# Gated halves summed in four pieces on TensorE, logits one step later, transfers reordered, projections column-tiled

## The edit

`combine` no longer reads sums made by GpSimd: TensorE adds even and odd halves itself, in four groups of four column tiles instead of two, accumulated in one PSUM bank. The groups stand at the steps g = 1, 2, 3 and 4 of the softmax stage, where both stood at g = 4. Seconds 13 and 14 are computed at g = 0 and 15 at g = 1, where it was one at each of g = 0, 1, 2. The logits go from step 12 and `u_bank` to step 13 and `g_bank`. The projections of t, q and k are four column tiles each. One dependent step in the split of the maxima is gone. The attention blocks beside the first gelu steps are divided 4, 2, 2 instead of 3, 3, 2. SyncE places the maxima before it restacks t, and restacks q at the start of the softmax stage instead of the end of the gelu stage. GpSimd splits t, q and k without additions between them.

```diff
-ATTEND_AT = {0: (0, 1, 2), 1: (3, 4, 5), 2: (6, 7)}
+ATTEND_AT = {0: (0, 1, 2, 3), 1: (4, 5), 2: (6, 7)}
-MAX0, LOGITS = 11, 12
+MAX0, LOGITS = 11, 13
+SECONDS_AT = {0: (13, 14), 1: (15,)}
-         "logits": U, ...
+         "logits": G, ...
@@ SyncE, softmax_phase
                 place_max(1, p)
                 if more:
+                    restack_q(1 - p)
                     restack_k(1 - p)
@@ SyncE, gelu_phase
+                place_max(0, p)
                 if early:
                     wait(sp, ring_full, ring_s.now)
                     restack_t(1 - p)
-                place_max(0, p)
-                if early:
-                    restack_q(1 - p)
@@ GpSimd
-            def add_halves(j):
-                pool.wait_ge(g_free, uses.full(("sec", 2 * j + 1)))
-                nc.gpsimd.tensor_tensor(gated[:, 2 * j, :], gated[:, 2 * j, :], gated[:, 2 * j + 1, :],
-                                        ALU.add).then_inc(halves_added, 1)
...
                 if early:
                     power()
-                for j in range(FH - 2):
-                    add_halves(j)
-                    if early and j == 2:
-                        split_t()
-                    if early and j == 3:
-                        split_q()
-                    if early and j == 4:
-                        split_k()
+                    split_t()
+                    split_q()
+                    split_k()
@@ VectorE, take_mT
                 link(nc.vector.tensor_copy(parts[:, 0, :], src))
-                link(nc.vector.tensor_tensor(m_tmp[:, :], src, parts[:, 0, :], ALU.subtract))
-                nc.vector.tensor_copy(parts[:, 1, :], m_tmp[:, :]).then_inc(free[at], 1)
+                nc.vector.tensor_tensor(parts[:, 1, :], src, parts[:, 0, :], ALU.subtract)
+                nc.vector.tensor_tensor(m_tmp[:, :], src, parts[:, 0, :], ALU.subtract).then_inc(free[at], 1)
@@ TensorE, project
-                mm(banks[at][:, :], weight[:, :], xnT[:, :], start=True, stop=True).then_inc(full[at], 1)
+                for q in range(4):
+                    cols = slice(32 * q, 32 * (q + 1))
+                    ins = mm(banks[at][cols, :], weight[:, cols], xnT[:, :], start=True, stop=True)
+                ins.then_inc(full[at], 1)
@@ TensorE, combine
-            def combine():
-                claim("comb")
-                for group in range(2):
-                    pe.wait_ge(halves_added, added_s.up(FH // 2))
-                    for q in range(4):
-                        ins = mm(c_bank[32 * q:32 * (q + 1), :], head_sum[:, group, :], gated[:, 8 * group + 2 * q, :],
-                                 start=(group == 0), stop=(group == 1), skip_group_check=True)
-                ins.then_inc(c_full, 1)
+            def combine(group):
+                if group == 0:
+                    claim("comb")
+                if group == 3:
+                    pe.wait_ge(g_free, uses.full(("sec", PAIRS - 1)))
+                for q in range(4):
+                    ins = mm(c_bank[32 * q:32 * (q + 1), :], head_sum[:, group // 2, :],
+                             gated[:, 8 * (group // 2) + 2 * q + group % 2, :],
+                             start=(group == 0), stop=(group == 3), skip_group_check=True)
+                if group == 3:
+                    ins.then_inc(c_full, 1)
@@ TensorE, softmax_phase
-                    if g < LAG:
-                        second(PAIRS - LAG + g)
+                    for n in SECONDS_AT.get(g, ()):
+                        second(n)
+                    if g in (1, 2):
+                        combine(g - 1)
+                    if g == 3:
+                        pe.wait_ge(u_free, uses.full(("sec", PAIRS - 2)))
+                        combine(2)
                     if g == 4:
-                        combine()
+                        combine(3)
                         pe.wait_ge(prob_ready, prob_s.at(8))
                     if g >= 4:
                         attend(0, [2 * (g - 4), 2 * (g - 4) + 1])
```

More of the change, by code:

```diff
@@ L85 @@
 TURN_XN, PROJ_T, PROJ_Q, PROJ_K = 7, 8, 9, 10
-MAX0, LOGITS = 11, 12
+MAX0, LOGITS = 11, 13
+SECONDS_AT = {0: (13, 14), 1: (15,)}
 S, C, U, G = range(4)
 PLACE = {"o0": U, "o1": G, "values": U, "back": G, "out": U, "xn": G, "t": U, "q": G, "k": U, "max0": G,
-         "logits": U, "max1": S, "att0": U, "att1": G, "comb": C, "gates0": S, "gates1": C}
+         "logits": G, "max1": S, "att0": U, "att1": G, "comb": C, "gates0": S, "gates1": C}
 def place(use):
@@ L276, in program @@
         hid_ready, prob_ready = sem("hid_ready"), sem("prob_ready")
-        halves_added = sem("halves_added")
         residual_ready, y_out = sem("residual_ready"), sem("y_out")
@@ L451, in split_k @@
                 split(k32[:, :], k_parts, k_split)
-            def add_halves(j):
-                pool.wait_ge(g_free, uses.full(("sec", 2 * j + 1)))
-                nc.gpsimd.tensor_tensor(gated[:, 2 * j, :], gated[:, 2 * j, :], gated[:, 2 * j + 1, :],
-                                        ALU.add).then_inc(halves_added, 1)
             def softmax_phase(more):
                 uses.phase(uses_of_softmax(more))
-                add_halves(FH - 2)
-                add_halves(FH - 1)
                 pool.wait_ge(xr_in, xr_s.up(16))
@@ L513, in gate_exp @@
             def gate_exp(logits_free):
-                act.wait_ge(u_free, logits_free)
+                act.wait_ge(g_free, logits_free)
                 nc.scalar.activation(pz[:, :], z[:, :], ACT.Exp).then_inc(pz_ready, 1)
@@ L625, in take_logits @@
             def take_logits():
-                dve.wait_ge(u_full, uses.full("logits"))
-                zp = u_bank[:, :].rearrange("p (r e) -> p r e", r=R)
+                dve.wait_ge(g_full, uses.full("logits"))
+                zp = g_bank[:, :].rearrange("p (r e) -> p r e", r=R)
                 link(nc.vector.tensor_reduce(per_head(0, False), zp, AX.X, ALU.max))
-                nc.vector.tensor_tensor(by_expert(z), zp, per_head(0), ALU.subtract).then_inc(u_free, 1)
+                nc.vector.tensor_tensor(by_expert(z), zp, per_head(0), ALU.subtract).then_inc(g_free, 1)
             def keep_first(one, n):
@@ L740, in softmax_phase @@
                 if more:
-                    dve.wait_ge(u_free, z_made)
+                    dve.wait_ge(g_free, z_made)
                     route_first()
@@ L800, in prologue @@
                 take_logits()
-                dve.wait_ge(u_free, uses.full("logits"))
+                dve.wait_ge(g_free, uses.full("logits"))
                 dve.wait_ge(rows_in, 16)
@@ L825, in _ @@
             mm = nc.tensor.matmul
-            xn_s, gate_s, hid_s, prob_s, added_s, t_in_s, q_in_s, k_in_s, m_in_s = (Count() for _ in range(9))
+            xn_s, gate_s, hid_s, prob_s, t_in_s, q_in_s, k_in_s, m_in_s = (Count() for _ in range(8))
             uses = Uses()
@@ L850, in logits @@
                 for j in range(NT):
-                    ins = mm(u_bank[:, j * P:(j + 1) * P], t32[:, j * P:(j + 1) * P], emb_sb[:, :], start=True, stop=True)
-                ins.then_inc(u_full, 1)
+                    ins = mm(g_bank[:, j * P:(j + 1) * P], t32[:, j * P:(j + 1) * P], emb_sb[:, :], start=True, stop=True)
+                ins.then_inc(g_full, 1)
             def turn_gates():
```

## The computation

```python
xn = layernorm(x)                                   # x: (16, 512, 128)
# attention: blocks of 64; block 0 sees all keys, the others their own block and its neighbours
q, k, v = xn @ Wq + bq, xn @ Wk + bk, xn @ Wv + bv
att = softmax(q_block . k_window / sqrt(8)) @ v_window
# experts: t has 8 heads of 16 per token
t = (xn @ Wm + bm).reshape(-1, 16)
w = softmax(t @ expert_emb)                         # 16 logits
top2 = top_k(w, 2)
hmid = gelu(einsum('td,edi->tei', t, W1) + b1)      # (tokens*heads, 16 experts, 64)
eo = einsum('tei,eio->teo', hmid, W2) + b2
comb = sum over top2 of eo * w
x + (att @ Wo + bo) + (comb @ Wo' + bo')
```

## Baseline

| | before |
|---|---|
| time, median of 3 runs | 1167.74 us (1167.57 to 1172.51) |
| the profiled execution | 1167.34 us |
| its span | 1165.2 us |
| mean granted TensorE clock | 0.964 |
| TensorE busy | 1021.5 us (88%) |
| VectorE busy | 904.0 us (78%) |
| ScalarE busy | 796.0 us (68%) |
| GpSimd busy | 457.1 us (39%) |
| of this, adding the halves (L456, x128) | 174.6 us |
| chain that ended last | PE 63%, DVE 19%, ACT 14%, issue 2% |

### Profiler output for the unedited kernel

One profiled execution on the slowest core, in us unless ns is written; L12 is line 12 of the kernel. 1 busy time (PEld: TensorE's weight loads), 2 busy tenths in 40 slices (PEclk: granted clock), 3 DMA queues, 4 the chain that ended last, 5 costly groups with the idle time before them and its releaser, 6 DMA issues.

```text
span 1165.2 us, 41157 instructions
## 1 busy us (share of the span) xinstructions
PE 1021.5 (88%) x17952; PEld 493.6 (42%) x17952; DVE 904.0 (78%) x1760; ACT 796.0 (68%) x882; POOL 457.1 (39%) x411
## 2 busy tenths in 40 slices
PE   2498989889898998989899898998989899898996
PEld 1134435354443544435354443534435344443534
DVE  8788797787788778787777788877787787788771
ACT  0368676676867668676675867667666675867683
POOL 4454251624426253351624426262351624416121
PEclk9699999999999999999999999999989999999999
DMA  1763747456284554647456274653637456274530
GB/s 58 144 126 84 149 96 134 89 107 124 69 161 81 118 102 98 140 82 134 89 107 124 71 161 85 124 110 81 137 81 145 79 111 120 69 155 77 107 72 21
DMA packets 114172, 122.96 MB, mean 106 GB/s; under 512 B 19053, under 2 KB 80877, under 8 KB 113886
## 3 DMA queue, kind: packets, MB, share of 16 engines
q1 hardware_dynamic: 113994, 120.33, 51.6%
HBM read 10.24 MB, written 4.19 MB: 12 GB/s over the span
## 4 chain that ended last, share of the span: by engine, by line
PE 63%; DVE 19%; ACT 14%; issue 2%; SPq 1%; POOL 0%; DMA 0%; ACTq 0%; DVEq 0%
PE ring L906 15%; ACT arena L535 10%; PE u_bank L918 9%; PE g_bank L918 8%; DVE mx L682 7%; PE s_bank L884 5%; PE g_bank L957 4%; PE ring L941 4%; PE c_bank L928 4%; PE u_bank L957 3%; PE u_bank L845 3%; DVE gated L705 3%; DVE v_dg L672 2%; ACT L535 2%; DVE xn L607 2%
## 5 line engine op out<-in xcount | busy, mean ns | idle before, releaser
L550 ACT ACTIVATE arena<-ring 128x1024 f32<-128x1024 f32 x512 | 498.0, 1021 | 281.1 <-PE ring L906 281.0
L456 POOL TENSOR_TENSOR gated<-gated 128x512 f32<-128x512 f32 x128 | 174.6, 1364 | 498.0 <-DVE gated L705 496.8
L906 PE MATMUL ring<-t_st,w_st 99*32 99x512 bf16 x4096 | 282.3, 388 | 0.0
L535 ACT ACTIVATE arena<-ring 128x1024 f32<-128x1024 f32 (+1 forms) x256 | 216.8, 927 | 43.8 <-PE ring L941 43.6
L682 DVE TENSOR_REDUCE mx<-s_bank 128x1 f32<-128x512 f32 (+1 forms) x256 | 159.5, 623 | 74.2 <-PE s_bank L884 71.4
L906 PEld LDWEIGHTS ring<-t_st,w_st 99*32 99x32 bf16 x4096 | 115.5, 98 | 195.0 <-issue 102.8
L682 DVE TENSOR_REDUCE mx<-c_bank 128x2 f32<-128x384 f32 (+1 forms) x384 | 165.6, 459 | 0.0
L941 PE MATMUL ring<-q_st,k_st 64*64 64x64 bf16 (+2 forms) x4096 | 100.0, 216 | 52.1 <-ACT arena L535 46.6
L918 PE MATMUL g_bank<-arena,weights 128*32 128x512 f32 x1024 | 143.3, 633 | 0.0
L918 PE MATMUL u_bank<-arena,weights 128*32 128x512 f32 x1024 | 137.4, 604 | 0.0
L705 DVE SCALAR_TENSOR_TENSOR gated<-u_bank,first,gated 128x512 f32<-128x512 f32 x128 | 96.0, 750 | 39.0 <-PE u_bank L918 35.4
(11 more groups left out here) (115 smaller groups left out, 1303.2 us busy)
## 6 DMA issues: line engine op xcount, KB each, us to landing
gated<-gates SPq DMA_DIRECT2D x256, 256.0 KB, 5.4
t_st<-t_parts SPq DMA_DIRECT2D x96, 128.0 KB, 4.6
q_st<-q_parts SPq DMA_DIRECT2D x96, 128.0 KB
k_st<-k_parts SPq DMA_DIRECT2D x96, 128.0 KB, 2.6
xt<-in_x SPq DMA_DIRECT2D x16, 256.0 KB, 5.1
y<-in_x SPq DMA_DIRECT2D x16, 256.0 KB, 3.2
out<-y SPq DMA_DIRECT2D x16, 256.0 KB, 5.6
q_st<-m_parts SPq DMA_DIRECT2D x192, 4.0 KB, 2.2
```

The source lines that it names most:

```text
L456: nc.gpsimd.tensor_tensor(gated[:, 2 * j, :], gated[:, 2 * j, :], gated[:, 2 * j + 1, :], ALU.add).then_inc(halves_added, 1)
L535: nc.scalar.activation(prob_half[g // 4][:, g % 4, at:at + UNIT_WIDTH[n]], src, ACT.Exp).then_inc(prob_ready, 1)
L550: nc.scalar.activation(hid[:, gi % G_RING, :, :], ring[:, gi % 2, :, :], ACT.Gelu).then_inc(hid_ready, 1)
L906: ins = mm(ring[32 * q:32 * (q + 1), gi % 2, a, :], w1_st[:, t * P + 32 * q:t * P + 32 * (q + 1)], t_st[p][:, h, :], start=True, stop=True)
```

## Timing with the edit

The kernel now needs 4.7% less time.

The changed kernel took 1115.64 us (median of 4 runs, 1114.34 to 1116.88). The kernel before, on the same chip, took 1170.12 us (1167.57 to 1172.92). The ratio is 0.9534, with a 95% interval of 0.9502 to 0.9566.

A forecast was written before the change was run, and what follows sets the result against it. TensorE, busy for nearly all of the gelu stage, was taken as the bound, so its waits and slow stretches count. Terms of 29, 25 and 3 us sum to -57 us, 52 kept: 1116 us, range 1092 to 1146.

The forecast's parts named there:

- waits that would reappear: On VectorE: some removed waits come back, so of the summed gain of 57 us only 52 is kept.
- The places: Softmax stretch around the combine, and around the logits: the two places where TensorE waits or runs slowly; the change affects both.
- The softmax term: Softmax stage: combine spread over four groups, three in gaps, brings the gates' transposes about 1.8 us earlier; 29 us over 16 batches.
- The logits term: Around the logits: one step later, in the other bank, they wait less; 1.7 us of 3.5 lost, 25 us over 15 batches.
- The projections, 3 us: Projections of t, q, k: tiling each can save the difference of 1.06 and 0.99 us; 3 us over 48.
- GpSimd's additions, called off the path: GpSimd's additions of halves ahead of the combine: dropping them was said to be off the path, with no gain credited.
- The way to slower: Softmax stage: two added groups, 32 us, find no gap as ScalarE's ring stalls; logits' wait only moves; about 1190 us; slower 0.06.

## Afterwards

### Why the prediction was right on the time and wrong on the parts

The forecast was 1116 us; 1115.64 us was measured. That it came so close is luck, because terms that were too large and too small cancelled: 29 us forecast for the softmax stage against 13.5 measured, 25 us around the logits against 40.9 in the gelu stage, 3 us for the projections against none, and 5 us taken off the sum for waits that would reappear.

The main cause of the gain lies in the gelu stage, on VectorE: TensorE waited for the queue that runs from the split of the maxima to the gating, and its clock fell behind the wait. The part of the change that shortens this queue most is the new split. With its old form put back alone, in an otherwise changed kernel, the time rose from 1115.64 to 1145.93 us, 30 of the 54 us. Both effects are in that one run: a longer queue on VectorE ahead of the scores and logits, and a TensorE clock that falls behind the wait in 9 of 14 rounds.

These 30 us hold for the changed kernel and are no fixed share. Undone one at a time, the split (30.3 us), the combine (6.9), the logits (2.9) and the projections (0.3) add up to 40 us and not to 54. In the kernel before, the logits' move alone took off 24.7 us. The new split alone was not put into the kernel before.

**The places.** The prediction said that the change acts in two places, the softmax stage behind the combine and the gelu stage around the logits, where TensorE waits and then runs slowly. That was right. By ScalarE's loads of its function tables, which mark the start of each stage, the gelu stages lost 40.9 us in all and the softmax stages 13.5 us, of 52.6 us of span (start and end of the run took about 2 us back).

**The softmax term, 29 us, was about twice too large.** The prediction took a combine of 3.33 us with ScalarE idle for 3.25 us behind it, and laid the pieces of a softmax stage end to end to get 1.8 us per batch. The idle time does not come behind the combine: it ran from 517.40 to 520.65 us and the combine from 516.37 to 519.70, so most of it is the same time. And 3.33 us was the combine of a batch in which the clock had fallen; in a batch at 2.4 GHz the same instructions take 1.88 us, and the stage takes 17.52 us with the old combine and 17.50 us with the new one. The spread saves nothing at full clock: ScalarE's idle gaps there were 0.25 and 1.66 us before and are 1.11 and 0.77 us after, as two added groups of about 1 us take what the spreading gives. What it does give is steadier work for TensorE. Its waits for ScalarE fell from 46.6 to 15.3 us, and no softmax stage loses clock, where 8 of 15 had lost 1.63 us each: 13 us. With the old combine and GpSimd's additions put back alone, 8 of 15 lost it again. The time was 1122.58 us, only 6.9 us more, as the gelu stages of that run were 0.37 us shorter.

**The logits term, 25 us, named the right wait, but the later logits do not remove it.** The prediction saw that TensorE waits for the maxima's split and the gating behind it, and credited 1.7 us per batch, lost clock included, to the logits' place one step later. At full clock that move is worth 0.3 us per batch: with the logits put back alone the kernel took 1118.49 us, 2.9 us more. Put alone into the kernel before, the move took off 24.7 us, close to the term, but again only 0.3 us per batch at full clock. Most of the rest came from rounds in which the clock no longer fell (1 gelu stage of 14 instead of 9, 5 softmax stages of 15 instead of 8).

The prediction did not price the other edit, which makes the second bf16 part straight from PSUM. It takes 1.12 us per batch out of the chain on VectorE: the split took 1.65 us, and 2.77 us with its old form back (2.50 in the kernel before, where other GpSimd operations ran beside it). One of two steps on SBUF alone is gone, and such a step lasted until GpSimd's operation ended (0.96 to 1.15 us instead of 0.28). The Trainium skill's page "SBUF — State Buffer", section "SBUF: two separate sides", says that VectorE and GpSimd share a port pair as an exclusive lock, held for a whole instruction, and that a VectorE operation with two SBUF inputs needs it against a GpSimd operation that reads SBUF. The trace agrees for the last subtraction, 0.84 us beside such a GpSimd operation and 0.28 us without. The copy with one SBUF input was held up as well, 0.96 us. The same section of the Trainium skill lets such a copy contend with GpSimd in a two-port mode; no row shows which mode it ran in.

**The clock.** At full clock a gelu stage went from 50.35 to 48.62 us, which is 24 us over 14 batches, and 9 of the 14 had been 1.6 us longer still because the clock fell to 1.2 GHz behind the wait: 14 us. The prediction counted lost clock inside its terms without separating it. With the 13 us of the softmax stage, the clock is about half of the whole gain, and the spread of the times fits that: 5.4 us before, 2.5 after.

**The projections, 3 us.** A projection in four column tiles with the next second's four tiles behind it takes 1.85 us instead of 2.05, so the term was three times too small at its place (0.2 us by 48 instead of 0.07). It still changed the time by nothing: with whole projections the kernel took 1115.96 us, because there the split's last step began only as a GpSimd operation ended, and took 0.28 us instead of 0.84.

**GpSimd's additions, called off the path.** At full clock that is right for the softmax stage, which is no longer with them than without. But where GpSimd's other operations fall in time matters: with the additions back between them the gelu stage was 48.25 us, shorter than the 48.62 us of the changed kernel, and the split's last step 0.45 us.

**The way to slower** (the two added groups find no gap, about 1190 us) came half true: the groups cost what their spreading gains, but no more.

**Left open.** What decides whether the clock falls isn't settled. Between the first and the last gelu stage it never fell in the changed kernel, nor with the logits, the combine or the projections put back alone; in these four TensorE waited 0.9 us at most for the maxima or the gating. With only the logits moved in the old kernel TensorE had waits of up to 1.4 us ahead of the scores, 25.8 us in all, and the clock fell in 1 gelu stage of 14; with only the old split in the new kernel, at 29.2 us of the same wait and the same longest one, it fell in 9. Of the 1.73 us by which a gelu stage became shorter at full clock, 0.32 us remain when both the logits and the split are put back (50.03 us against 50.35); which part gives them was not traced. The moved transfers and the new division of the attention blocks were not tried alone.

### What to carry to other kernels

Read more than one round of a loop before an instruction is priced: a row from a round in which the clock had fallen makes the work look twice as costly, and the gain from hiding it too. Look at what VectorE's short steps read: one on SBUF alone beside a busy GpSimd can take as long as GpSimd's operation, and reading PSUM again instead can be cheaper than copying. When several edits come together, undo each alone, and look at the sum too: here two lines on VectorE carried more than the spread combine or the moved logits, and the parts undone one by one did not add up to the whole.

### What the runs showed of the hardware that was not expected

A VectorE step on 32x128 elements with all its data in SBUF took 0.28 us alone and 0.84 to 1.27 us when a GpSimd operation on SBUF had most of its time still to run, ending 0.08 to 0.15 us after it. A step with PSUM as a source stayed at 0.27 to 0.28 us.

A wait of 1.4 us on TensorE could cost more through the clock than by itself: with the old split put back, the stretch behind one such wait ran at a mean granted clock of 0.66, and 9 gelu stages of 14 were 1.63 us longer than the others.

Four column tiles of a 128x512 projection and the four tiles of the next projection (a second) behind them took 1.85 us; one matmul over the whole array and the same four tiles took 2.05 us.
